# Building the first expert tile of a routed MLP with 0/1 matrix products instead of scatter, load and transpose

**Profiler page.** How to read it: one execution, slowest core, us unless ns; L and a number is a source line. 1 busy time by engine, 2 the same in 40 slices (tenths; PEclk the granted TensorE clock), 3 DMA queues, 4 the chain that set the end, 5 groups by cost and what they waited for, 6 DMA issues and landing times.

```text
span 545.6 us, 11478 instructions
## 1 busy us (share of the span) xinstructions
PE 498.3 (91%) x3956; PEld 445.3 (82%) x3957; DVE 317.3 (58%) x623; ACT 223.8 (41%) x404; POOL 117.6 (22%) x173
## 2 busy tenths in 40 slices
PE   7999989999999999999999798888899999999910
PEld 6889879888888797888988577777899999999910
DVE  5366483774855837648557778755354444444346
ACT  4464454454444544545445555521323222323200
POOL 2021121220201111202023434664000000000264
PEclk9999999999999999999999889997999999999975
DMA  6828899796896976858956677852019686991133
GB/s 208 285 74 295 273 371 285 238 344 203 265 335 201 310 231 193 293 165 268 313 184 239 262 310 292 306 188 88 21 41 357 217 325 231 360 363 41 58 99 126
DMA packets 55756, 126.30 MB, mean 231 GB/s; under 512 B 11440, under 2 KB 30384, under 8 KB 55728
## 3 DMA queue, kind: packets, MB, share of 16 engines
q1 hardware_dynamic: 48144, 116.36, 61.4%
q10 hardware_dynamic: 6048, 5.38, 3.0%
q0 software_dynamic: 1536, 4.20, 2.4%
HBM read 72.92 MB, written 53.00 MB: 231 GB/s over the span
## 4 chain that ended last, share of the span: by engine, by line
PE 71%; DVE 9%; DMA 7%; issue 6%; ACT 3%; POOL 2%; SPq 0%; ACTq 0%; POOLq 0%; DVEq 0%
PE ps_qkgv L1257 16%; PE ps_qkgv L1509 14%; PE ps_y L1309 8%; PE ps_y L1534 8%; PE ps_qkgv L1269 7%; DMA wf_raw<-in_wf 6%; PE ps_o L1294 3%; DVE wf_l L925 3%; PE ps_s L1283 2%; PE ps_y L1411 2%; PE ps_o L1241 2%; PE ps_s L1550 2%; POOL v_all L779 1%; PE ps_y L1369 1%; PE ps_qkgv L1427 1%
## 5 line engine op out<-in xcount | busy, mean ns | idle before, releaser
L711 POOL TENSOR_TENSOR sq_acc<-sq_acc,o_sq 128x512 f32<-128x512 f32 x30 | 44.7, 1491 | 212.7 <-ACT o_sq L523 210.1
L1257 PE MATMUL ps_qkgv<-xh,w_l 128*128 128x512 f32 x192 | 65.7, 423 | 0.0
L1257 PE MATMUL ps_qkgv<-xh,w_h 128*128 128x512 f32 x192 | 59.6, 391 | 1.5 <-ACT w_h L485 1.5
L1257 PE MATMUL ps_qkgv<-xl,w_h 128*128 128x512 f32 x192 | 60.0, 394 | 0.0
L925 DVE TENSOR_TENSOR wf_l<-wf_raw,wf_h 128x1162 fp32r<-128x1162 f32 x30 | 55.1, 1836 | 0.0
L877 DVE SCALAR_TENSOR_TENSOR go<-tg,ps_o 128x512 f32<-128x512 f32 x32 | 22.0, 688 | 45.9 <-issue 27.1
L536 ACT ACTIVATE wf_h<-wf_raw 128x1162 fp32r<-128x1162 f32 x30 | 35.3, 1177 | 22.6 <-DMA wf_raw<-in_wf 22.6
L1257 PEld LDWEIGHTS ps_qkgv<-xh,w_h 128*128 128x128 f32 x192 | 36.0, 188 | 9.9 <-ACT w_h L485 1.6
L1257 PEld LDWEIGHTS ps_qkgv<-xl,w_h 128*128 128x128 f32 x192 | 36.1, 188 | 8.1
L1509 PE MATMUL ps_qkgv<-w_l,xt_h 128*128 x160 | 40.2, 332 | 1.5 <-DVE xt_l L1194 1.5
L1190 DVE TENSOR_TENSOR hid<-act_h,ps_qkgv 128x352 f32<-128x352 f32 x40 | 20.8, 522 | 35.5 <-ACT act_h L642 35.4
(11 more groups left out here) (226 smaller groups left out, 1114.6 us busy)
## 6 DMA issues: line engine op xcount, KB each, us to landing
wf_raw<-in_wf SPq DMA_DIRECT2D x30, 581.0 KB, 5.9
wf_hi<-wf_h SPq DMA_DIRECT2D x30, 581.0 KB, 6.4
wf_lo<-wf_l SPq DMA_DIRECT2D x30, 581.0 KB, 3.3
w_h<-wf_hi SPq DMA_DIRECT2D x32, 544.0 KB, 5.5
w_l<-wf_lo SPq DMA_DIRECT2D x32, 544.0 KB, 9.4
x_sorted<-zero SPq DMA_DIRECT2D x8, 1024.0 KB, 7.6
w_raw<-in_wa SPq DMA_DIRECT2D x16, 384.0 KB, 6.1
y_sorted<-zero SPq DMA_DIRECT2D x3, 1024.0 KB, 7.9
```

The lines of the kernel that those rows point to most:

```text
L711: nc.gpsimd.tensor_tensor(half, half, o_sq[s % 2][:, :], ALU.add).then_inc(s_sqa, 1)
L1257: ins = mm(bank[:, :], w[:, k, which, :], x[:, k, toks], start=(i == 0), stop=(i == len(passes) - 1))
```

**Old kernel.**

- median of 3 runs: 548.86 us (547.0 to 549.45)
- the profiled execution: its time, its span: 547.34 us, 545.6 us
- busy PE, DVE, ACT, POOL, share of the span: 91%, 58%, 41%, 22%
- mean granted TensorE clock, share of full speed: 0.969
- chain that ended last: PE, DVE, DMA, issue, ACT, POOL: 71%, 9%, 7%, 6%, 3%, 2%
- the loop's last steps and the tables (360 to 380 us): PE, DVE busy: 17.36 us, 11.03 us of 20
- the experts' steady part (420 to 440 us): PE, DVE busy: 20.00 us, 7.89 us of 20

**Task.**

```python
probs = softmax(x @ Wg.T)                      # x: the output of the second LayerNorm, "x2"
topk_vals, topk_idx = top_k(probs, 2)
topk_vals = topk_vals / sum(topk_vals)
combine = zeros((T, 8)).at[arange(T)[:, None], topk_idx].add(topk_vals)
for e in range(8):
    h = silu(x @ w1[e].T) * (x @ w3[e].T)      # 256 -> 704
    out = out + combine[:, e:e+1] * (h @ w2[e].T)
x = layernorm(x + out)
```

**Change tried.** For tile 0 of the experts nothing is read back from DRAM. Slots 0 to 127 of the sorted order belong to expert 0, so the smaller of a row's two slots tells whether the row is in this tile and where. For each token tile q a 0/1 matrix [128 tokens x 128 rows] (in_first, equal to `rows_n == first_f`) is made, for q = 0 to 3 by GpSimd behind the tile's scatter and for q = 4 to 7 by VectorE. TensorE adds x2 transposed times this matrix over the 8 token tiles, 16 fp32 products of 128 columns, into a part of PSUM that is still free (first_bank), and from there xt_h and xt_l of tile 0 are made. The products take the place of the `keep_busy` calls of the last steps and of the one with 14; one with 6 is new, in stage 0. All rows are still scattered, and tiles 1 and 2 are the first that are loaded, between the two SiLU halves of stage 0. Further: expert 0 always gets at least one tile, its weights are addressed by constants, the slots of tile 5 are read a step earlier, the counts are turned into tiles ahead of the last slots, the exponential of the routing weights moves ahead of the experts, the routing weights are made in stage 0 instead of stage 1, and the tables behind `end` are worked out after tile 0 has been split.

```diff
         numbers = sb("numbers", [P, TABLE])
+        first_f = sb("first_f", [P, TT])
...
         rms_r = sb("rms_r", [P, TT])
+        rows_n = sb("rows_n", [P, P])
+        in_first = k_all[:, 0:TT // 2, :, :].rearrange("p b h t -> p (b h) t")
...
         s_tot, s_r, s_w = sem("totals_counted"), sem("table_step"), sem("weight_step")
+        s_of, s_ofd = sem("first_rows_marked"), sem("late_first_rows_marked")
...
         ps_x1, ps_x = ps_y0, ps_y1
+        first_bank = sc_all[:, 1:1 + KT, 512 - P:512]
...
         CROSS_STEPS = range(-4, TT + 3)
-        CONSTS = 5
+        CONSTS = 6
+        FIRST_BY_POOL = 4
...
-            act.wait_ge(s_row, 1)
+            act.wait_ge(s_dif, 1)
+            nc.scalar.activation(ratio[:, :], ratio[:, :], ACT.Exp).then_inc(s_rexp, 1)
...
-            first_rows = [row_at(i) for i in range(2)]
-            act.wait_ge(s_scat, 2 * TT * 16)
-            for i in range(2):
-                load_tile(first_rows[i], i)
-            act.wait_ge(s_tab, 1)
-            bounds = step_counts(act)
-            act.wait_ge(s_dif, 1)
-            nc.scalar.activation(ratio[:, :], ratio[:, :], ACT.Exp).then_inc(s_rexp, 1)
...
                 nxt = 1 - par
-                if h and t:
+                early = not later(i, 1)
+                if h and t and not early:
                     r = row_at(i + 2)
-                if h and t:
...
                     for c in range(2):
+                        if early and c == 1:
+                            act.wait_ge(s_row, 1)
+                            rows = [row_at(n) for n in (1, 2)]
+                            act.wait_ge(s_scat, 2 * TT * 16)
+                            for n in (1, 2):
+                                load_tile(rows[n - 1], n % 2)
+                            act.wait_ge(s_tab, 1)
                         act.wait_ge(s_h[c], i + 1)
-                        if later(i, 1):
+                        if not early:
...
                         act.wait_ge(s_h[1], i)
-                    nc.scalar.activation(xt_h[nxt][:, :, :].rearrange("p k t -> p (k t)"), ps_x1[:, 0:HID], ACT.Copy
-                                         ).then_inc(s_tH, 1)
+                    from_bank = ps_x1[:, 0:HID].rearrange("p (k t) -> p k t", k=KT) if later(i, 0) else first_bank
+                    nc.scalar.activation(xt_h[nxt][:, :, :], from_bank, ACT.Copy).then_inc(s_tH, 1)
...
-            expert_steps(act, expert_stage, bounds)
+            expert_steps(act, expert_stage, None)
...
                            allow_small_or_imprecise_dtypes=True).then_inc(s_rc, 1)
+            nc.gpsimd.iota(rows_n[:, :], pattern=[[1, P]], base=0, channel_multiplier=0,
+                           allow_small_or_imprecise_dtypes=True).then_inc(s_const, 1)
...
                 nc.gpsimd.tensor_copy(slot_of[:, q, :], slot_f[:, q, :]).then_inc(s_slots, 1)
-                pool.wait_ge(s_slots, q + 1)
+                pool.wait_ge(s_slots, q + min(q, FIRST_BY_POOL) + 1)
...
                         in_=x2[:, q, :], in_offset=None).then_inc(s_scat, 16)
+                if q < FIRST_BY_POOL:
+                    nc.gpsimd.tensor_scalar(first_f[:, q:q + 1], slot_f[:, q, 0:1], slot_f[:, q, 1:2], None,
+                                            ALU.min).then_inc(s_slots, 1)
+                    pool.wait_ge(s_slots, 2 * q + 2)
+                    if q == 0:
+                        pool.wait_ge(s_sc, 2)
+                    nc.gpsimd.tensor_scalar(in_first[:, q, :], rows_n[:, :], first_f[:, q:q + 1], None, ALU.is_equal
+                                            ).then_inc(s_of, 1)
...
+            made = [0]
+            def table_step(ins):
+                made[0] += 1
+                ins.then_inc(s_r, 1)
+                dve.wait_ge(s_r, made[0])
+            def first_rows(q):
+                dve.wait_ge(s_pos, 2 * q + 2)
+                table_step(tt(first_f[:, q:q + 1], slot_f[:, q, 0:1], slot_f[:, q, 1:2], ALU.min))
+                nc.vector.tensor_scalar(in_first[:, q, :], rows_n[:, :], first_f[:, q:q + 1], None, ALU.is_equal
+                                        ).then_inc(s_ofd, 1)
+            ts1 = nc.vector.tensor_scalar
+            NT = TABLE
...
                     tt(sofar[:, q + 1, :, :], sofar[:, q, :, :], pick[:, q, :, :], ALU.add).then_inc(s_both, 1)
-                if has(p - 3) and not has(p):
+                if has(p - 3) and p > TT:
+                    if p == TT + 2:
+                        tt(ratio[:, :], best[:, :, 1], best[:, :, 0], ALU.subtract).then_inc(s_dif, 1)
+                        dve.wait_ge(s_tot, 1)
+                        table_step(tt(counts[:, :], ps_s[:, 0:E], base[:, :], ALU.subtract))
+                        ts1(counts[:, 0:1], counts[:, 0:1], 1.0 / P, 0.5, ALU.mult, ALU.max)
+                        table_step(ts1(counts[:, 1:E], counts[:, 1:E], 1.0 / P, None, ALU.mult))
                     slots_of(p - 3)
+                    first_rows(p - 3)
+                if p == TT:
+                    first_rows(p - 3)
...
+                    slots_of(p - 2)
+                    dve.wait_ge(s_const, CONSTS)
+                    first_rows(p - 3)
...
-            made = [0]
-            def table_step(ins):
-                made[0] += 1
-                ins.then_inc(s_r, 1)
-                dve.wait_ge(s_r, made[0])
-            ts1 = nc.vector.tensor_scalar
-            NT = TABLE
-            dve.wait_ge(s_tot, 1)
-            table_step(tt(counts[:, :], ps_s[:, 0:E], base[:, :], ALU.subtract))
-            table_step(ts1(counts[:, :], counts[:, :], 1.0 / P, None, ALU.mult))
...
+            def tile_low(i, par):
+                bank = ps_x1[:, 0:HID].rearrange("p (k t) -> p k t", k=KT) if later(i, 0) else first_bank
+                dve.wait_ge(s_tH, i + 2)
+                tt(xt_l[1 - par][:, :, :], bank, xt_h[1 - par][:, :, :], ALU.subtract).then_inc(s_tT, 1)
+            tile_low(-1, 1)
...
-            tt(ratio[:, :], best[:, :, 1], best[:, :, 0], ALU.subtract).then_inc(s_dif, 1)
...
-            def order_and_weights():
+            def order():
...
+            def weights_of_rows():
...
                            sc_all[:, 2 * c + 1, 0:HB], ALU.mult).then_inc(s_hm[c], 1)
-                if t:
-                    dve.wait_ge(s_tH, i + 2)
-                    tt(xt_l[1 - par][:, :, :].rearrange("p k t -> p (k t)"), ps_x1[:, 0:HID],
-                       xt_h[1 - par][:, :, :].rearrange("p k t -> p (k t)"), ALU.subtract).then_inc(s_tT, 1)
+                if isinstance(i, int) and i == 0:
+                    weights_of_rows()
+                if t and later(i, 0):
+                    tile_low(i, par)
...
                 if isinstance(i, int) and i == 1:
-                    order_and_weights()
+                    order()
...
+            def first_products(q0, q1):
+                for q in range(q0, q1):
+                    if q < FIRST_BY_POOL:
+                        pe.wait_ge(s_of, q + 1)
+                    else:
+                        pe.wait_ge(s_ofd, q - FIRST_BY_POOL + 1)
+                    for k in range(KT):
+                        ins = mm(first_bank[:, k, :], x2[:, q, k * P:(k + 1) * P], in_first[:, q, :],
+                                 start=(q == 0), stop=(q == TT - 1))
+                    if q == TT - 1:
+                        ins.then_inc(s_tt, 1)
...
                     counts_of(p - 3)
+                    if p == TT + 1:
+                        first_products(3, 4)
...
                     if not has(p):
-                        keep_busy(2, ps_sc[0][:, 2 * P:4 * P], ones[:, :], wc[:, 0, :])
+                        pe.wait_ge(s_sub, 2 * TT)
+                        first_products(0, 2)
...
-            keep_busy(14, ps_o[:, 0:HID], ones[:, :], wc[:, 0, :])
+                    if not has(p):
+                        first_products(2, 3)
+            first_products(4, TT)
...
                             ins = mm(sc_all[:, 2 * c + g, 0:HB], x[par][:, k, :],
-                                     w[:, bass.ds(at, 1), col:col + HB].rearrange("p a n -> p (a n)"),
+                                     (w[:, at:at + 1, col:col + HB] if isinstance(at, int) else
+                                      w[:, bass.ds(at, 1), col:col + HB]).rearrange("p a n -> p (a n)"),
...
                     at1 = pe.value_load(one(place, i - 1), min_val=0, max_val=SLOTS - 1)
-                if t:
-                    pe.wait_ge(s_xt[nxt], 8 * (i + 3) if par else 8 * (i + 2))
-                    if later(i, 0):
-                        pe.wait_ge(s_tT, i + 1)
+                if t and later(i, 0):
+                    if not later(i, 1):
+                        keep_busy(6, ps_x[:, 0:HID], ones[:, :], wc[:, 0, :])
+                    pe.wait_ge(s_xt[nxt], 8 * (i + 1) if par else 8 * (i + 2))
+                    pe.wait_ge(s_tT, i + 1)
...
                     ins.then_inc(s_yd, 1)
-                if t:
-                    if not later(i, 0):
```

(4 more changed lines are left out.)

**Effect.** The edit saved 1.1% of the run time.

The changed kernel takes 542.33 us (median of 4 runs, 541.1 to 544.36) against 549.15 us for the kernel before on the same occasion (547.0 to 552.65): a ratio of 0.9892, 95% interval 0.9856 to 0.9929. It is 1.1% or about 6 us faster. In a further comparison the ratio was 0.987 (0.9805 to 0.9934).

A forecast was written before the change was run, and what follows sets the result against it. VectorE's queue was taken to bound tile 1, cutting tile 0's 6 to 7 us head start to 2.1 to 3.7 us, or about 1 if the clock fell; 2.5 us off 548.86 gave 546.3 us, range 543.8 to 549.3.

The forecast's parts named there:

- mechanism: Between loop and experts: load and turn leave tile 0's path, but VectorE's queue before tile 1 gives back most of it.
- the five terms: VectorE before tile 1: tables 4.6 us, loop bounds 1.4, SiLU products 1.0, routing weights 1.7, low part 0.4; together 9.3.
- Failed step 1: Between loop and experts: tile 0 starts between 373.5 and 375, 6 to 7 us earlier.
- the sum behind the last slots: Before tile 0: slots at 370.3; VectorE 0.4 us, last matrix 0.5, four token tiles' products 1.8 to 3.5, two 0.4 copies.
- Failed step 2: At tile 0: a falling clock adds up to 4 us, leaving about 1 us gain; so 2.5 us is taken off.
- these six: New idle products in stage 0: they come on the path if the clock falls during tile 0's products.
- Failed step 3: Whole kernel: 2.5 us off the median of 548.86, range 543.8 to 549.3, with no term for chance half-clock stretches.
- The strongest way to the other side: Loop delayed some 0.5 us a tile, half clock into tiles 0 and 1: about 551 us; chance of slower 0.08.

**Why the prediction was right in its mechanism and wrong in its size.**

**The main cause of the gain is that expert tile 0 no longer waits for its rows to go to DRAM and back, so that its hidden products run beside VectorE's tables and not behind them.** With one wait put back in front of it, for the scatters to land, and nothing loaded for it, the kernel took 548.1 us against 548.13 for the kernel before: the whole gain was gone. Tiles 0, 1 and 2 then started 4.1 to 4.2 us later than with the whole change, one for one, though the clock stayed full. The order on VectorE is needed as well. With the tables put ahead of tile 0's split, as in the kernel before, and no wait for DRAM, the time was 548.71 us, ratio 0.9999 (about 1 us of that loss came from idle products that I had added).

To compare profiles I measure from a mark, the start of the loop's last 32 context products. From there to the end of the profiled span it is 186.2 us before and 182.0 after, a gain of 4.2 us; in a second profile of the changed kernel it is 182.8. In the kernel before the scatters and the load bound tile 0, and not the idle products printed in its chain: in a trace of that kernel with one unused table added, tile 0's turn waited for its loaded rows after the idle products had ended, and its hidden products started at 21.56 us behind the mark, against 21.40. The load there landed 2.1 us after its issue; the Trainium skill, page "DMA: Bandwidth & Descriptors", table of the two cost components, gives about 2.0 us of fixed cost for a DMA that GpSimd issues, with the time of the bytes on top, and the measured total of this load, which ScalarE issues, is near that.

**What gave back part of the head start.** The prediction said that tile 0 would start 6 to 7 us earlier, that VectorE's tables, loop bounds, products with SiLU, routing weights and the low part of tile 1 would then stand in line, 9.3 us from tile 0's low part to tile 1's start, and that tile 1 would gain only 2.1 to 3.7 us. The mechanism was right and this term too: the line took 9.14 us (370.49 to 379.63 in the trace after); the five terms as written add up to 9.1 and not 9.3. That it is the bound was shown by lengthening it: with 1.4 us of slot ordering added to VectorE in front of tile 1, tile 1 started 1.4 us later.

**Failed step 1: tile 0's start.** The prediction put it at 373.5 to 375, that is 14.1 to 15.6 us behind the mark (its own terms add up to 373.8 to 375.5); it was 13.35. The step that failed is the sum behind the last slots: the last 0/1 matrix and then, one after the other, the 0/1 products of the last four token tiles, 1.8 to 3.5 us. In the trace after, these products took 1.91 us, at full clock, but they began before the last matrix was made: it was ready 11.4 us behind the mark (368.61), and only 0.95 us of products were left behind it. It was also ready about 0.4 us sooner than forecast, the four records of the last count having taken 0.45 us instead of 0.85. So tile 0 gained 8.05 us and tile 1 4.85, not 2.1 to 3.7; by tile 2 the chain showed 4.5.

**Failed step 2: a discount in the wrong direction.** From 2.1 to 3.7 I went down to 2.5 us, because TensorE's clock might fall on tile 0. It did not. Between the loop and tile 0 TensorE was busy 1.89 and 1.81 us of two windows of 2 us, with the 0/1 products in its gaps, and the clock stayed at 2.4 GHz; before, it was busy 1.53 and 1.26 us at the same steps, and 1.2 GHz followed for 6.8 us. That the one made the other is not shown. The clock stayed full at these steps in five of the six profiles with the 0/1 products and in neither of the two without them, but in the sixth, the kernel with the tables put first, it fell there after the same work (busy 1.87 and 1.81 us). Nor is the clock there the source of the gain: before, the stretch fell mostly on idle products and cost the chain about 0.5 us, and the kernel with the wait put back kept the full clock and lost the whole gain.

After the change, tile 1 is where a fall would hurt. In the one profile without the six idle products of stage 0 the clock fell there, tile 1's products took 5.65 us instead of 4.10, and tile 2 started 0.6 us later; the kernel took 544.61 us, ratio 0.9936, which is not clear of the noise between it and the whole change. The prediction saw these six only as a cost. They delay nothing: tile 1 started 22.4 us behind the mark with and without them, since VectorE bounds it. The Trainium skill, "TensorE: Matmul & The Clock Gate", says that a hardware monitor gates the array between these two levels by how busy it was recently. The falls at tile 1 in this profile and in the one with the slot ordering added, after more idle time, agree with that; the sixth profile above shows that the busy time just ahead does not foretell a fall alone.

**Failed step 3: the term that was missing.** 4.2 us of gain from a median of 548.86 give 544.7, inside the range (543.8 to 549.3). The profile after showed 2.2 us more, from ahead of the mark: in the loop's first steps, near 314 us, the kernel before had 6.8 us at half clock and the changed kernel none. This is chance of the run and not the change. A second profile of the changed kernel had such a stretch again and a mark 2.1 us later, and the six profiles that have the whole change and the same code up to the mark reach it at 356.6 to 361.2 us. It spreads the times of one kernel widely: the kernel before took 544.6 to 553.3 us in its runs, and my range had no term for it. So it was partly luck that the first median came out as low as 542.33 us; the second, 543.91, lies in the range. Between the means of 8 runs of the changed kernel (542.7) and 43 of the kernel before (548.3) there are 5.5 us. The 1.3 us beyond the 4.2 can be the change's or the small number of runs; that stays open.

**The strongest way to the other side** did not come: GpSimd's four 0/1 matrices and VectorE's extra steps were to delay the loop by 0.5 us a tile, and a half clock was to reach into tiles 0 and 1. The loop from a step near its middle to the last context products took 18.01 us before and 18.02 after, with GpSimd busy 121.7 instead of 117.6 us.

**What to carry to other kernels.**

When data that is already on chip goes through DRAM only to be sorted, the first tile can be made on TensorE by 0/1 products while the scatters run; the gain is the head start minus what some other engine's queue gives back, so list that engine's instructions in program order up to the second tile, and move behind the first tile what does not need to stand ahead of it. Price new TensorE work by what is left of it behind its last input, and at both clocks, since the half clock of the idle stretch that it replaces need not stay. Idle products can be worth keeping where a wait is left just ahead of real products. Compare profiles from a common mark, not from the start of the span.

**What the runs showed of the hardware that was not expected.**

- Half-clock stretches come and go between executions of the same code. One profile of the changed kernel had one in the loop's steps near 314 us (32 context products in 1.86 us instead of 1.06) and one on the last expert tile, another had neither, and the spans were 542.1 and 539.2 us.
- The same work does not always get the same clock. With the same products up to that step, busy 1.87 and 1.81 or 1.89 and 1.81 us of two windows of 2 us, the clock fell under the last 0/1 products in one profile (16 records in 3.17 us) and stayed full in five (1.91 us).
- The clock can fall on TensorE just as work resumes: without the six idle products it was busy 0.67, 0.44 and 1.20 of three windows of 2 us at a granted 1.00, 1.00 and 0.99, with no single wait over 2.4 us, and then fell to 0.50 for 3.4 us on tile 1's products.
- GpSimd took four 0/1 matrices more in the loop (busy 8.10 us instead of 7.16 between 340 and 350 us, 8.20 instead of 6.23 between 350 and 360) and the loop's pace stayed at 18.0 us over the same steps.
